# Four-layer graph network on one core: layer 2's scores by head with the constant as tanh's bias, weight setup spread over neighbouring layers, and layer 3's norms on GpSimd

**Trace summary.** One profiled execution on the slowest core, in us unless ns is written; L12 is line 12 of the kernel. 1 busy time (PEld: TensorE's weight loads), 2 busy tenths in 40 slices (PEclk: granted clock), 3 DMA queues, 4 the chain that ended last, 5 costly groups with the idle time before them and its releaser, 6 DMA issues. The chain is left out here.

```text
span 1957.8 us, 75236 instructions
## 1 busy us (share of the span) xinstructions
PE 1865.9 (95%) x29840; PEld 1739.6 (89%) x29840; DVE 1315.1 (67%) x3055; ACT 865.8 (44%) x1802; POOL 613.5 (31%) x711
## 2 busy tenths in 40 slices
PE   7999999899999789999999999999999799999997
PEld 7889888799999689999999999999999688888886
DVE  6677777567667445555555555555555399999997
ACT  5677777455555322232332332232323245544443
POOL 3565565222222001111111111101111066666665
PEclk9999999899999899999999999999999899999999
DMA  3322222433232211100011110011110022222221
GB/s 111 84 72 76 82 82 77 152 104 95 86 94 87 68 29 35 35 29 27 27 33 33 33 31 24 27 33 33 33 33 28 16 60 67 66 66 66 66 66 61
DMA packets 149394, 113.68 MB, mean 58 GB/s; under 512 B 42945, under 2 KB 148801, under 8 KB 149313
## 3 DMA queue, kind: packets, MB, share of 16 engines
q1 hardware_dynamic: 149312, 112.52, 19.5%
HBM read 78.93 MB, written 33.55 MB: 57 GB/s over the span
## 5 line engine op out<-in xcount | busy, mean ns | idle before, releaser
L272 POOL TENSOR_TENSOR ln_rstd<-ln_var_eps,minus_half 128x2 f32<-128x2 f32 x128 | 91.3, 713 | 695.1 <-DVE ln_var_eps L265 695.1
L1699 ACT ACTIVATE l_cat_hi<-banks 128x512 fp32r<-128x512 f32 x128 | 69.6, 596 | 269.8 <-PE banks L1909 269.8
L179 PE MATMUL banks<-ln_hT_hi,square_w_hi_held 128*128 128x256 f32 x512 | 151.1, 295 | 3.6 <-DVE square_w_lo_held L648 3.2
L289 ACT ACTIVATE ln_h<-ln_x,ln_shift,ln_rstd 128x256 f32<-128x256 f32 x256 | 139.4, 596 | 30.4 <-DVE ln_shift L279 26.6
L179 PE MATMUL banks<-ln_hT_hi,l_g_w_hi 128*128 128x256 f32 x512 | 148.6, 290 | 4.1 <-PEq L2008 4.1
L179 PE MATMUL banks<-l_wh_w_hi,ln_hT_hi 128*128 128x256 f32 (+1 forms) x512 | 148.6, 290 | 0.0
L179 PE MATMUL banks<-l_cat_hi,l_aw_hi 128*128 128x256 f32 x512 | 145.3, 284 | 1.0 <-DVE l_cat_lo L1773 1.0
L180 PE MATMUL banks<-ln_hT_lo,square_w_hi_held 128*128 128x256 f32 x512 | 142.8, 279 | 0.0
L181 PE MATMUL banks<-l_wh_w_hi,ln_hT_lo 128*128 128x256 f32 (+1 forms) x512 | 142.7, 279 | 0.0
L180 PE MATMUL banks<-l_wh_w_lo,ln_hT_hi 128*128 128x256 f32 (+1 forms) x512 | 142.5, 278 | 0.0
L1684 POOL TENSOR_TENSOR l_c_diag<-l_wh,constants_sb 128x256 f32<-128x256 f32 x64 | 38.0, 615 | 333.6 <-DVE l_wh L1766 333.6
(11 more groups left out here) (234 smaller groups left out, 6462.2 us busy)
## 6 DMA issues: line engine op xcount, KB each, us to landing
hidden<-y SPq DMA_DIRECT2D x96, 256.0 KB, 2.1
ln_x<-hidden SPq DMA_DIRECT2D x96, 256.0 KB, 2.7
x_res<-hidden SPq DMA_DIRECT2D x96, 256.0 KB, 2.9
ln_x<-x SPq DMA_DIRECT2D x32, 256.0 KB, 2.8
x_res<-x SPq DMA_DIRECT2D x32, 256.0 KB, 3.0
out<-y SPq DMA_DIRECT2D x32, 256.0 KB, 2.1
l_adj_u<-adj SPq DMA_DIRECT2D x96, 16.0 KB, 2.3
l_stage_attnT<-L_attnT SPq DMA_DIRECT2D x4, 256.0 KB, 3.2
```

The source lines that it names most:

```text
L179: nc.tensor.matmul(out, lhs(lh), rhs(rh), start=start, stop=False, skip_group_check=True)
L272: self.nc.gpsimd.tensor_tensor(self.rstd[:, g.slot], self.var_eps[:, g.slot], self.core.minus_half[:, 0:PAIRS], ALU.pow).then_inc(self.rst ...
L289: last = self.nc.scalar.activation(self.h[:, u, p, :], self.x[:, u, p, :], ACT.Relu, bias=self.shift[:, u, p:p + 1], scale=self.rstd[:, u, ...
L1699: nc.scalar.activation(in_cat(cat_hi, i), of_two_heads(i), ACT.Relu).then_inc(cat_hi_ready.sem, 1)
```

**Starting point.**

| what | us |
|---|---|
| median of three runs | 1966.75 |
| profiled execution, time | 1959.6 |
| its span | 1957.8 |
| PE / DVE / ACT / POOL busy in the span | 1865.9 / 1315.1 / 865.8 / 613.5 |
| layer 2, stretch 900 to 1500: PE / DVE / ACT / POOL busy | 600.00 / 339.83 / 179.77 / 70.25 |
| layer 3, stretch 1620 to 1640: PE / DVE / ACT / POOL busy | 19.00 / 18.78 / 10.55 / 12.98 |
| stretch 650 to 660 (setup begins): PE / DVE / ACT busy | 5.34 / 2.67 / 0.60 |
| stretch 680 to 690 (setup ends): PE / DVE / ACT busy | 5.91 / 6.87 / 2.09 |
| layer 3, wait of GpSimd for the clamped norms, 25 steps | 40.2 |

**Computes.**

```python
# layer 0 and layer 1: masked attention, 8 and 4 heads (with biases as given)
attn = softmax(where(mask, q k^T * scale, -big)); x = x + (attn v) Wo + bo
# layer 2: 4 heads
Wh = einsum('bni,hoi->bhno', h, W) + bW
e = einsum('bhno,hop->bhnp', Wh, attn)
scores = einsum('bhnp,bhmp->bhnm', e, Wh)
A_mat = tanh(where(adj[:, None], scores, 0.0))
hp = relu(einsum('bhnm,bhmo->bhno', A_mat, Wh))
ha = concat_heads(hp) @ A_w.T;  hf = h @ fc_w.T
coeff = sigmoid(hf @ g1_w.T + ha @ g2_w.T + gbias)
x = x + hf * coeff + ha * (1 - coeff)
# layer 3: 8 heads
m = h @ map_w.T + map_b
n = sem / max(norm(sem), 1e-8)              # sem: m by heads of 32
cos_adj = (einsum('bhsd,bhtd->bhst', n, n) * ~sm > 0.1)
p = softmax(where(sm, NEG, q k^T / sqrt(dk))) * keep    # q, k from m
adj_h = cos_adj * p
out = relu((adj_h @ sem_h) @ gcn_W.T / (adj_h.sum(-1) + 1.0))
x = x + out
```

**Change tried.**

- Layer 2: the scores are computed by head, with `gT` (the keys' product) stationary and `hT` moving, 32 products of 64 columns in place of 8 of 256; the term by token is no longer added on TensorE but given to tanh as its bias by partition, one ScalarE operation for each head and pair. `c_diag`, its two parts, and the constant matrix are gone. All of `hp` comes in one run, in four banks instead of two; VectorE and ScalarE change their order to suit.
- Layer 3: the sum of squares and the clamp go to GpSimd, as five halving additions and a max; the multiplication of `kept` is gone.
- Setup: the products of `attn` and `wb` go into the last steps of layer 1; the fold of layer 3's weights goes behind a step of layer 2; in between, products are reordered and their loads split. The product is taken the other way round (`attn` in place of its transpose).

```diff
@@ layer 2, ScalarE
-                                         ACT.Tanh).then_inc(th_ready.sem, 1)
+                    after(act, wh_ready, c2)
+                    for h in range(H):
+                        for p in range(PAIRS):
+                            col = (p * H + h) * S
+                            last = nc.scalar.activation(th[:, p, h], ps[:, B_S, col:col + S], ACT.Tanh,
+                                                        bias=wh[:, p, H * D + h:H * D + h + 1], scale=1.0)
+                    last.then_inc(th_ready.sem, 1)
                 if c2.exists(groups):
                     after(act, ha_in_psum, c2.back(1))
-                    round_hp(0)
-                    round_hp(1)
+                    for i in range(H):
+                        round_hp(i)
...
-                if c2.exists(groups):
-                    round_hp(2)
-                    round_hp(3)
-                if b1.exists(groups):
-                    after(act, c_diag_ready, b1)
-                    after(act, scores_in_psum, b1.back(1))
-                    nc.scalar.activation(c_diag_hi[:], c_diag[:], ACT.Copy).then_inc(c_diag_hi_ready.sem, 1)
@@ layer 2, GpSimd
-                    after(pool, wh_ready, b1)
-                    after(pool, c_diag_lo_ready, b1.back(1))
-                    for p in range(PAIRS):
-                        last = nc.gpsimd.tensor_tensor(
-                            c_diag[:, p], wh[:, p, H * D:WC].unsqueeze(2).to_broadcast([P, H, S]),
-                            core.eye64[:].unsqueeze(1).to_broadcast([P, H, S]), ALU.mult)
-                    last.then_inc(c_diag_ready.sem, 1)
@@ layer 2, VectorE
                     split_hp(0)
                     split_hp(1)
+                    split_hp(2)
                 if b1.exists(groups):
                     evacuate_wh(0)
-                    evacuate_wh(1)
-                for i in (2, 3):
-                    if c2.exists(groups):
-                        split_hp(i)
-                    if b1.exists(groups):
+                if c2.exists(groups):
+                    split_hp(3)
+                if b1.exists(groups):
+                    for i in range(1, 4):
                         evacuate_wh(i)
-                if b1.exists(groups):
                     evacuate_wh(4)
                     evacuate_wh(5)
-                    after(dve, c_diag_hi_ready, b1)
-                    after(dve, scores_in_psum, b1.back(1))
-                    nc.vector.tensor_tensor(c_diag_lo[:], c_diag[:], c_diag_hi[:],
-                                            ALU.subtract).then_inc(c_diag_lo_ready.sem, 1)
@@ layer 2, banks
-        B_HP, B_HA = (5, 6), (7, 5)
+        B_HP, B_HA = ((5, 6), (4, 7)), (7, 5)
@@ layer 2, TensorE, scores
                     u = c2.slot
-                    after(pe, g_ready, c2)
-                    after(pe, c_diag_lo_ready, c2)
-                    after(pe, th_ready, c2.back(1))
-                    columns = [slice(p * H * S, (p + 1) * H * S) for p in range(PAIRS)]
+                    after(pe, g_ready, c2, apart=core)
+                    if first_products(g.back(1)):
+                        pe.wait_ge(next_weights.made.sem, next_weights.SMALL_MADE)
+                    after(pe, th_ready, c2.back(1), apart=core)
                     for p in range(PAIRS):
-                        for half in (c_diag_hi, c_diag_lo):
-                            nc.tensor.matmul(ps[:, B_S, columns[p]], core.same_batch[:],
-                                             half[:, p].rearrange("q h t -> q (h t)"),
-                                             start=p == 0 and half is c_diag_hi, stop=False, skip_group_check=True)
-                    for p in range(PAIRS):
-                        for b in range(2):
-                            t0 = p * P + b * S
+                        for h in range(H):
+                            col = (p * H + h) * S
                             for c in range(KC):
-                                last = nc.tensor.matmul(ps[b * S:(b + 1) * S, B_S, columns[p]], ln.hT[:, u, c, t0:t0 + S],
-                                                        gT[:, :, c, t0:t0 + S], start=False, stop=True,
-                                                        skip_group_check=True)
+                                for b in range(2):
+                                    toks = slice(p * P + b * S, p * P + (b + 1) * S)
+                                    last = nc.tensor.matmul(ps[b * S:(b + 1) * S, B_S, col:col + S], gT[:, h, c, toks],
+                                                            ln.hT[:, u, c, toks], start=c == 0, stop=c == KC - 1,
+                                                            skip_group_check=True)
...
                     after(pe, wh_ready, c2)
-                    product_hp(0)
-                if b1.exists(groups):
-                    product_wh(0)
-                    product_wh(1)
-                if c2.exists(groups):
-                    product_hp(1)
-                if b1.exists(groups):
-                    for i in range(2, 6):
+                    product_hp()
+                if b1.exists(groups):
+                    for i in range(6):
                         product_wh(i)
...
+                if first_products(g):
+                    next_weights.fold(pe)
@@ layer 2, TensorE, product_hp
+                def product_hp():
+                    if first_products(g.back(1)):
+                        pe.wait_ge(next_weights.made.sem, next_weights.MADE)
+                    after(pe, cat_lo_ready, c2.back(1), apart=core)
+                    after(pe, blend_steps, c2.back(1), apart=core)
...
-                    for hh in range(2):
-                        h = 2 * k + hh
+                    for h in range(H):
+                        banks = B_HP[h // 2]
...
-                                        last[b] = nc.tensor.matmul(ps[half * S:(half + 1) * S, B_HP[b], col:col + S],
+                                        last[b] = nc.tensor.matmul(ps[half * S:(half + 1) * S, banks[b], col:col + S],
...
-                    for b in range(2):
-                        last[b].then_inc(hp_in_psum.sem, 1)
+                        if h % 2 == 1:
+                            for b in range(2):
+                                last[b].then_inc(hp_in_psum.sem, 1)
@@ weights of layer 2: in layer 1's last steps
+    def load_wh_w(self, sp):
+
+        sp.wait_ge(self.attn_wb_in_psum.sem, 8)
+        for c in range(KC):
+            sp.dma_start(self.wh_w[:, c], rows(self.w["WT"])[:, c]).then_inc(self.wh_w_loaded.sem, 16)
+
+    def place_bias(self, dve, loaded_early):
+        dve.wait_ge(loaded_early.loaded.sem, loaded_early.all)
+        self.core.nc.vector.tensor_copy(self.wb[:, :, D], self.b_col[:]).then_inc(self.b_placed.sem, 1)
...
+    def multiply(self, pe, chunks, loaded_early):
+
+        nc, ps = self.core.nc, self.core.ps
+        for k in chunks:
+            h, oc = divmod(k, KC)
+            if k == 0:
+                pe.wait_ge(loaded_early.loaded.sem, loaded_early.all)
+                pe.wait_ge(self.b_placed.sem, 1)
+            if k >= 2:
+                pe.wait_ge(self.attn_wb_ready.sem, k - 1)
+            for pc in range(KC):
+                last = nc.tensor.matmul(ps[:, 2 - k % 2, 0:D + 1], self.attn[:, h * KC + pc, oc * P:(oc + 1) * P],
+                                        self.wb[:, h * KC + pc, :], start=pc == 0, stop=pc == KC - 1)
+            last.then_inc(self.attn_wb_in_psum.sem, 1)
+
+    def evacuate(self, act, chunks):
+        for k in chunks:
+            act.wait_ge(self.attn_wb_in_psum.sem, k + 1)
+            self.core.nc.scalar.activation(self.attn_wb[:, k], self.core.ps[:, 2 - k % 2, 0:D + 1],
+                                           ACT.Copy).then_inc(self.attn_wb_ready.sem, 1)
...
                     queries()
+                if products_in(g, 1):
+                    after(pe, k_ready, g.back(2))
+                    products.multiply(pe, (0,), early)
                 if not direct and e.exists(groups):
                     transpose_o()
+                if products_in(g, 1):
+                    after(pe, v_act_ready, g.back(2))
+                    after(pe, v_dve_ready, g.back(2))
+                    products.multiply(pe, (1,), early)
+                if products_in(g, 2):
+                    products.multiply(pe, (6, 7), early)
+                if products_in(g, 1):
+                    products.multiply(pe, (2, 3), early)
...
@@ layer 3, GpSimd
                     after(pool, m_ready, b1)
-                    after(pool, norm_sq_ready, b1.back(2))
                     nc.gpsimd.tensor_tensor(m_sq[:, u], m[:, u], m[:, u], ALU.mult).then_inc(m_sq_ready.sem, 1)
+                    after(pool, m_sq_ready, b1)
+                    nc.gpsimd.tensor_tensor(part16[:, u], m_sq[:, u, :, 0:16], m_sq[:, u, :, 16:32],
+                                            ALU.add).then_inc(norm_parts.sem, 1)
+                    after(pool, norm_parts, b1, 1)
```

(117 more changed lines are left out.)

185 lines of the change are left out of this document (75 added, 110 removed).

**Effect.** Faster: a run takes 3.2% less time than it did.

| | us |
|---|---|
| before, median of four runs | 1964.03 (1956.73 to 1969.16) |
| after, median of four runs | 1900.9 (1896.74 to 1903.49) |
| ratio | 0.9676, 95% interval 0.9652 to 0.9699 |
| profiled spans | 1957.8 and 1901.7 |

A forecast was written before the change was run, and what follows sets the result against it. TensorE was taken to bound layer 2, VectorE layer 3 with TensorE close behind, and a chain of setup the stretch between layers 1 and 2. Setup -10, layer 2 -10 and layer 3 -22 gave 1967 - 42 = 1925 us, range 1898 to 1948.

The forecast's parts named there:

- the three parts: The forecast's terms: setup between layers 1 and 2 -10 us, layer 2 -10 us, layer 3 -22 us.
- the third part: Layer 2's term: constant's products go, scores' product in 64 records, net -0.3 us in each of 32 steps, -10 us.
- Setup, predicted -10 us: Between layers 1 and 2: some 17 us go, about 2 us return in the tail and 5 us in layer 2.
- Layer 2, predicted -10 us: Layer 2 on TensorE: 0.56 us of constant's products go, scores from 2.00 to 2.2 us; -0.3 us in 32 steps.
- The strongest way to slower: Layer 2's score weight loads don't overlap, 75 ns each: 4.8 us a step instead of 2.56, +72 us, time 2007 us.
- The eight small tanh: Layer 2: eight in place of one stay hidden, as TensorE wants their result only 6 us later.
- Layer 3, predicted -22 us: Layer 3: VectorE loses about 1.0 us of a 12.0 us step, TensorE leaves about 11.4; -0.7 us in 32 steps.

**Why the prediction was right, and where its sum was short.**

The prediction was 1925 us, in a range of 1898 to 1948; measured 1900.9 us, near its lower end. It had the direction, and two of the three parts near their size; it left out a cost that made the third part less than half of what it is.

**Main cause.** The kernel is 63 us faster (1964.03 to 1900.9) because three limits came down: TensorE does 0.75 us less in each of 32 steps of layer 2 (24 us), VectorE is busy 0.8 us less in each step of layer 3, so that the step fell to TensorE's own length (24 us, by the run with layer 3 as before), and the chain between layers 1 and 2 became shorter (14.5 us in the run with that part alone).

**Setup, predicted -10 us: the sum right, its terms not.** The prediction said that 17 us would go from the setup, by a first product that hides in layer 1's tail and a fold of layer 3's weights that moves into layer 2, and that 2 us would come back in the tail and 5 us in layer 2. In the trace the tail is 3.5 us shorter, though it now holds that product: TensorE's idle time there is filled, and its granted clock from 650 to 655 is 1.00 where it was 0.50. The block itself, from layer 1's last result to layer 2's first product taken up, is 11.4 us shorter (24.1 in place of 35.5), not 17: the term by token, 3.6 us on TensorE before, takes 8.0 us in its new form (5.4 us in an execution in which the clock stayed up). The way from there to layer 2's first result is 3.1 us longer, with a fold of 6.7 us on TensorE. Together that is 11.8 us less; with the setup alone the kernel took 1945.99 us, 14.5 us less than before (10 to 20). That -10 came so near is in part luck.

**Layer 2, predicted -10 us: the step that failed.** The prediction counted only the constant's products (0.56 us) and the scores (2.0 to 2.2 us), -0.3 us a step. Measured: -0.75 us a step, 24 us from first to last result. The scores and the constant were right in size, -0.37 us a step: with the old scores put back the kernel took 1911.19 us, 13 us more. What was missing from the sum is hp: its 128 small products (64x64 tiles) stood in two runs among full-size products, and now stand in one. Their own time falls from 2.18 to 2.02 us and that of the products around them from 5.84 to 5.63 us. With the two runs restored the step was 0.37 us longer and the kernel took 1912.3 us, 16 us more. The Trainium skill, "TensorEngine Tiling (Array Packing)", section "Key Properties", says that changing the tiling mode drains the engine; the trace agrees so far that the pair of switches that went had cost 0.37 us, while a drain as such shows in no record. The prediction read the diff's arithmetic and not the places where the shape of the tile changes.

**The strongest way to slower did not come, and it hung on the order of the loops.** The prediction gave 75 ns for each of the 64 score products if their weight loads don't overlap, and 2007 us; no run shows the 75. In the changed kernel they take 32 ns, with neighbours in different halves of the array's columns. With the same products ordered so that neighbours share a half they took 52 ns, and the kernel 1944.98 us, 48 us over the changed kernel and still below the kernel before. The same page and section say that different tiles can load weights and multiply at the same time; the two orders agree with it (2.02 and 3.34 us for the same 64 records). So three quarters of the gain hung on where the loop over boards stands.

**The eight small tanh: hidden, as predicted.** TensorE waits for nothing in the steady steps of layer 2.

**Layer 3, predicted -22 us: right.** VectorE was said to lose 1.0 us of 12.0, and the step 0.7 us, down to TensorE's own 11.4 us (12.0 less 11.4 is 0.6, or 19 us; the sum was rounded up). Measured: the step fell from 12.06 to 11.28 us, 23.4 us less from first to last result. VectorE's busy time in a step fell by 0.8 us, as other small operations of it became slower (see below), and the chain that ended last now runs over TensorE, so the limit is the one forecast. Ahead of the first result 3.1 us were added; that stretch took 32.1 to 33.3 us in the three kernels with the norms on VectorE and 35.0 to 38.0 in the five with them on GpSimd. With layer 3 as before the kernel took 1921.92 us, 24 us more, and TensorE waited for VectorE's `linked` again (11.6 us in 25 steps). GpSimd was said to take some 2 us more and stay below the step: its six operations take 2.2 us, in place of the 1.6 us that it waited, and its other wait, for the variance, shrank from 56.9 us in 25 steps to 5.8. It is busy 264 of 300 us, where VectorE is 278 and TensorE 294, which the prediction didn't say. VectorE is just below the limit: one small operation put back (128x16) made it the limit again, layer 3's step 0.34 us longer, and the kernel took 1915.04 us.

The rest of the miss: the median before was taken as 1967 us and is 1964 with a fourth run, 3 us; layer 2 was short by 14 us; and of the 63 us between the medians the two profiled executions show 56.

**To carry over.**

On a full TensorE count the changes of tile shape as well as the columns: runs of small tiles should stand together (0.37 us here for one pair of switches), and inside a run neighbours should alternate between tiles that can work side by side (32 against 52 ns). Before moving work from a full VectorE to GpSimd, find what GpSimd waits for: here it waited 1.6 us a step for the very result that it now computes. Then look at which of VectorE's operations have both operands in SBUF. Look for idle time of an engine just ahead of a block that it is the limit of: here a product of that block hid there, and the granted clock of TensorE in that stretch was 1.00 in place of 0.50.

**What the runs showed that was not expected.**

**An addition of 128x16 on VectorE took three times as long beside a busy GpSimd.** `den` is made from two tensors in SBUF in the kernel before and in the one with only the multiplication of `kept` put back. In the first it took 174 to 178 ns, in the step looked at between two operations of GpSimd. In the second it took a median of 530 and at most 609 ns, in the step looked at beside GpSimd's first addition of parts of the norms (two operands in SBUF as well; 1711.19 to 1711.93, `den` 1711.39 to 1711.96). With one operand in PSUM it took 164 ns in the changed kernel. The same instruction in the three:

```profile
L1333 DVE TENSOR_TENSOR l_den<-l_kept,l_z x32: 174/176/178, 1587.5 to 1952.5; 128x16 f32<-128x16 f32 x32
```

```profile
L1386 DVE TENSOR_TENSOR l_den<-l_kept,l_z x32: 174/530/609, 1549.4 to 1901.3; 128x16 f32<-128x16 f32 x32
```

```profile
L1383 DVE TENSOR_TENSOR l_den<-banks,l_z x32: 162/164/175, 1553.6 to 1896.3; 128x16 f32<-128x16 f32 x32
```

(min, median and max ns; the kernel before, the one with `kept` back, the changed one.) In the changed kernel it is `factor`, two operations later and with two operands in SBUF, that is slower: a median of 239 and at most 403 ns, where it was 175 in the kernel before. With all of layer 3 as before, the norms on VectorE too, `den` was back at 174 to 178 ns. The Trainium skill, "GPSIMD Engine Reference", section "1. Specifications", says that GpSimd shares its SBUF interfaces with VectorE and contends with VectorE's instructions that have two SBUF inputs; these rows agree, though no run here varied GpSimd's work by itself.

**The granted clock fell while TensorE ran products of one column.** In the changed kernel the setup's term by token is made of such products, 664.57 to 672.61. Windows of that kernel (length; PE, PEld, DVE, ACT, POOL busy; granted clock; DMA):

```profile
665.00:667.00 2.00, 2.00 (x20) 2.00 (x19) 1.36 (x5) 2.00 (x8) 0.46 (x1) 0.99 0.00 0
667.00:669.00 2.00, 2.00 (x11) 2.00 (x11) 1.72 (x1) 1.01 (x2) 2.00 (x1) 0.50 0.00 0
...
677.00:680.00 3.00, 3.00 (x16) 3.00 (x16) 0.73 (x2) 0.00 (x0) 0.55 (x1) 0.50 0.56 162
680.00:683.00 3.00, 3.00 (x25) 3.00 (x25) 1.35 (x2) 0.00 (x0) 0.00 (x0) 0.90 0.02 5
```

PE counts as busy throughout, yet the clock goes from its upper level (2.4 GHz) to its lower (1.2 GHz) at 667, before the wait at the block's end, and stays there until after 680. Eight records of one column take 1.84 us in place of 1.03, and the first products of layer 2 run at half the clock.

In the run with the setup alone, the same products all ran at the upper level, and the clock fell just behind them; the last eight of such records in the changed kernel and in that run:

```profile
669.91 1.84 PE L2115 MATMUL banks<-l_stage_b_col,l_stage_attn_wb 128*128 128x1 f32 x8
```

```profile
668.37 1.03 PE L2143 MATMUL banks<-l_stage_b_col,l_stage_attn_wb 128*128 128x1 f32 x8
```

So in these traces the fall comes at different places of the same code, and what decides that stays open. Over the whole stretch from 640 to 730 the granted clock was no lower than before: 0.89 in the kernel before, 0.91 in the changed one, 0.94 with the setup alone and 0.96 with hp in two runs. As the clock differs so between executions, two single profiles differ by some us in this stretch.
